# Gram products of a DLRM tower dealt to four 32-column strips of TensorE, with copies and folds by strip

**Profiler page.** How to read it: one execution, slowest core, us unless ns; L and a number is a source line. 1 busy time by engine, 2 the same in 40 slices (tenths; PEclk the granted TensorE clock), 3 DMA queues, 4 the chain that set the end, 5 groups by cost and what they waited for, 6 DMA issues and landing times.

```text
span 134.7 us, 3376 instructions
## 1 busy us (share of the span) xinstructions
PE 113.9 (85%) x1432; PEld 102.1 (76%) x1432; DVE 59.2 (44%) x133; ACT 62.3 (46%) x115; POOL 76.9 (57%) x79
## 2 busy tenths in 40 slices
PE   0009868849995969799999999999999999999993
PEld 0007556538873757789999999999999899999981
DVE  0073669479757595564558231310531834001111
ACT  4063399679886887265644322521046062230111
POOL 1878787878788878778777777877820000700000
PEclk9999999976999999999999999999999999999999
DMA  6799848858699844112222322211210100110000
GB/s 77 191 227 192 249 145 223 230 148 248 198 255 262 244 154 140 56 49 63 76 75 59 91 56 58 62 47 51 63 39 21 29 5 0 29 22 0 0 0 1
DMA packets 7409, 13.93 MB, mean 103 GB/s; under 512 B 2345, under 2 KB 3570, under 8 KB 7395
## 3 DMA queue, kind: packets, MB, share of 16 engines
q1 hardware_dynamic: 4867, 8.89, 25.7%
q0 software_dynamic: 2528, 4.83, 13.3%
HBM read 13.11 MB, written 0.00 MB: 97 GB/s over the span
## 4 chain that ended last, share of the span: by engine, by line
PE 73%; DMA 16%; issue 3%; ACT 3%; SPq 2%; DVE 1%
PE ps_gram L436 22%; DMA tab<-tbl 16%; PE ps_mlp L447 12%; PE ps_mlp L492 9%; PE ps_mlp L496 7%; PE ps_turn L422 7%; PE ps_mlp L443 4%; PE ps_mlp L470 4%; PE ps_gram L447 4%; SPq L220 2%; ACT hi L280 2%; PE ps_gram L443 1%; PE ps_turn L544 1%; PE ps_mlp L477 1%; DVE lo L361 1%
## 5 line engine op out<-in xcount | busy, mean ns | idle before, releaser
L245 POOL DMA_INDIRECT rows<-store,idx_sb x72 | 74.1, 1030 | 24.4 <-issue 21.6
L492 PE MATMUL ps_mlp<-hot,hi 125*128 125x512 f32 x64 | 19.8, 461 | 17.6 <-ACT hi L280 14.1
L436 PE MATMUL ps_gram<-fields_t 128*27 128x26 f32 x1024 | 30.5, 187 | 1.0 <-ACT fields_t L280 0.8
L436 PEld LDWEIGHTS ps_gram<-fields_t 128*27 128x27 f32 x1024 | 29.1, 105 | 2.9 <-issue 1.1
L492 PEld LDWEIGHTS ps_mlp<-hot,hi 125*128 125x128 f32 x64 | 13.6, 222 | 22.2 <-ACT hi L280 12.0
L358 DVE TENSOR_SCALAR hot<-bid,row_sb 125x512 fp32r<-125x512 int32 x48 | 20.4, 492 | 13.8 <-DMA bid<-lookup_ids 13.7
L447 PE MATMUL ps_mlp<-folded,w_folded_sb 128*128 128x128 f32 x72 | 18.8, 397 | 0.0
L447 PEld LDWEIGHTS ps_mlp<-folded,w_folded_sb 128*128 128x128 f32 x72 | 18.0, 329 | 0.0
L496 PE MATMUL ps_mlp<-hot,lo 125*128 125x512 f32 x64 | 16.7, 405 | 0.0
L280 ACT ACTIVATE fields_t<-ps_turn 128x64 f32<-128x64 f32 (+7 forms) x16 | 10.7, 773 | 12.1 <-PE ps_turn L422 12.0
L268 DVE COPY stage<-ps_gram 27x448 f32<-27x448 f32 (+1 forms) x9 | 5.3, 586 | 23.4 <-PE ps_gram L436 23.4
(11 more groups left out here) (33 smaller groups left out, 82.4 us busy)
## 6 DMA issues: line engine op xcount, KB each, us to landing
tab<-tbl SPq DMA_DIRECT2D x8, 448.0 KB
bid<-lookup_ids SPq DMA_DIRECT2D x8, 250.0 KB
rows<-store,idx_sb POOLq DMA_INDIRECT x72, 5.0
w_folded_sb<-w_folded SPq DMA_DIRECT2D x1, 768.0 KB, 15.8
w_sb<-w SPq DMA_DIRECT2D x1, 512.0 KB, 9.2
tab<-tbl SPq DMA_DIRECT2D x8, 52.0 KB
dense_sb<-dense_t SPq DMA_DIRECT2D x1, 256.0 KB, 15.9
wd<-w_dense_a SPq DMA_DIRECT2D x1, 256.0 KB, 5.3
```

The lines of the kernel that those rows point to most:

```text
L245: pool.indirect_dma_start(out=rows[:, m, :], out_offset=None, in_=store[:, :], in_offset=bass.IndirectOffsetOnAxis(ap=idx_sb[:, m:m + 1], ...
L436: last = nc.tensor.matmul(ps_gram[0:N, u % 2, s // GB, at:at + NJ], fields_t[:, u * UNIT + s, :], fields_t[:, u * UNIT + s, 1:N], start=Tr ...
L492: nc.tensor.matmul(ps_mlp[:, k % 2, :], hi[:, k % 2, c, :], hot[:, k % 2, c, :], start=(c == 0), stop=False)
```

**Old kernel.**

| what | value |
|---|---|
| median of 3 runs | 136.44 us (135.67 to 137.14) |
| span of the profiled execution | 134.7 us |
| TensorE matmul busy | 113.9 us (85%) |
| VectorE, ScalarE, GpSimd busy | 59.2, 62.3, 76.9 us |
| chain that ended last: gram steps | 22% of the span |
| chain that ended last: TensorE in all | 73% of the span |
| L436, gram matmuls | 1024 instructions, 30.5 us busy |

**Reference program.**

```python
e = jnp.stack([tbl_0[ids[:, 0]], ..., tbl_25[ids[:, 25]]], axis=1)
combined = jnp.concatenate([dense_features[:, None, :], e], axis=1)      # 512 x 27 x 128
interactions = jnp.einsum('bnd,bmd->bnm', combined, combined)            # 512 x 27 x 27
flat = interactions[:, _TRIU_I, _TRIU_J]                                 # 512 x 351
h = jnp.concatenate([dense_features, flat, r_dense_features], axis=1)    # 512 x 607
h = jnp.maximum(h @ W_top1 + b_top1, 0.0)                                # 607 -> 512
h = jnp.maximum(h @ W_top2 + b_top2, 0.0)                                # 512 -> 256
y = h @ W_top3
```

**Modification.** The product of example k of a unit goes to one of four strips of 32 array columns, that is to PSUM partitions 0, 32, 64 or 96; consecutive matmuls go to different strips. Two units fill one PSUM bank, four banks are used in turn, and VectorE or ScalarE copies out two units at a time, `stage` with one instruction over all four strips, `folded` with four instructions for each strip. `stage` now holds each strip's 32 examples of a tile on the strip's own partitions, so that each of the seven fold DMAs becomes four, of 32 examples each. Three of the seven parts of the last tile's fold went through GpSimd's queue before, one does now. PSUM is cleared once at the start, since the copies read five partitions of each strip that no matmul writes. The ids are placed in another order on the host, and the dense rows by four copies.

```diff
-GB = UNIT // 2
+QUADS = 4
+PER_QUAD = 16
+GROUP = QUADS * PER_QUAD
+GROUPS = BATCH // GROUP
+SUBS = GROUP // UNIT
+PER_SUB = UNIT // QUADS
+RUN = TILE // QUADS
+GROUP_TILES = TILE // GROUP
+GRAM_BUFS = 4
...
-POOL_PARTS = 3
+POOL_PARTS = 1
...
-        stage = sb("stage", [N, 2, LONG, TILE])
+        stage = sb("stage", [128, 2, LONG, RUN])
...
-        ps_gram = psum("ps_gram", [128, 2, 2, 512])
+        ps_gram = psum("ps_gram", [128, GRAM_BUFS, 512])
...
-            for q, row, n, c, cs, j, i in parts:
-                eng.dma_start(folded[32 * q + row:32 * q + row + n, c:c + cs, t * TILE:(t + 1) * TILE],
-                              stage[i:i + n, t % 2, j - SHORT - 1:j - SHORT - 1 + cs, :])\
-                    .then_inc(folded_parts, 16)
+            for g in range(QUADS):
+                for q, row, n, c, cs, j, i in parts:
+                    at = t * TILE + g * RUN
+                    eng.dma_start(folded[32 * q + row:32 * q + row + n, c:c + cs, at:at + RUN],
+                                  stage[32 * g + i:32 * g + i + n, t % 2, j - SHORT - 1:j - SHORT - 1 + cs, :])\
+                        .then_inc(folded_parts, 16)
...
+            e = int(g0 > 0) if v == GROUPS - 1 else v % 2
+            grams = ps_gram[32 * g0:32 * g1, v % GRAM_BUFS, 0:PER_QUAD * NJ].rearrange("p (b j) -> p j b", j=NJ)
+            copy(stage[32 * g0:32 * g1, t % 2, :, at:at + PER_QUAD], grams[:, SHORT:]).then_inc(staged[e], 1)
+            for g in range(g0, g1):
+                grams = ps_gram[32 * g:32 * g + 32, v % GRAM_BUFS, 0:PER_QUAD * NJ].rearrange("p (b j) -> p j b", j=NJ)
+                to = t * TILE + g * RUN + at
+                for q in range(QS):
+                    rows_q = CHUNKS * (q + 1)
+                    last = copy(folded[32 * q:32 * q + rows_q, :, to:to + PER_QUAD],
+                                grams[0:rows_q, CHUNKS * q:CHUNKS * (q + 1)])
             last.then_inc(spread[e], 1)
...
+            nc.vector.memset(ps_gram[:], 0.0).then_inc(gram_cleared, 1)
...
-                for s in range(UNIT):
-                    at = (s % GB) * NJ
-                    last = nc.tensor.matmul(ps_gram[0:N, u % 2, s // GB, at:at + NJ], fields_t[:, u * UNIT + s, :],
-                                            fields_t[:, u * UNIT + s, 1:N], start=True, stop=True)
...
+                for k in range(PER_SUB):
+                    at = (sub * PER_SUB + k) * NJ
+                    for g in range(QUADS):
+                        b = u * UNIT + g * PER_SUB + k
+                        last = nc.tensor.matmul(ps_gram[32 * g:32 * g + N, v % GRAM_BUFS, at:at + NJ],
+                                                fields_t[:, b, :], fields_t[:, b, 1:N], start=True, stop=True)
+                if sub == SUBS - 1:
+                    last.then_inc(gram_ready, 1)
```

More of the change, by code:

```diff
@@ L90, in spread_count @@
 def spread_count(t, e):
-    return PER_TILE // 2 * (t + 1) + (e == 0 and t == TILES - 1)
+    return GROUP_TILES // 2 * (t + 1) + (e == 0 and t == TILES - 1)
 ORDER = """
@@ L182, in tower @@
         gram_ready = sem("gram_ready")
+        gram_cleared = sem("gram_cleared")
         staged = [sem("staged_v"), sem("staged_a")]
@@ L256, in copy_turned, with spread_grams @@
             last.then_inc(turn_copied[n % 2], 1)
[L258 to L264, removed]
-            if t >= 2:
[L266 to L274, removed]
+        def spread_grams(eng, copy, v, g0=0, g1=QUADS):
+            eng.wait_ge(gram_ready, v + 1)
+            t, at = v // GROUP_TILES, v % GROUP_TILES * PER_QUAD
+            if t >= 2:
+                eng.wait_ge(s_fold[t - 2], 16 * len(PARTS) * QUADS)
+            e = int(g0 > 0) if v == GROUPS - 1 else v % 2
[8 more added lines that the diff above has]
+                                grams[0:rows_q, CHUNKS * q:CHUNKS * (q + 1)])
             last.then_inc(spread[e], 1)
@@ L332, in _ @@
                     copy_turned(act, copy, n)
-                if step == "gram" and n % 2 == 1:
-                    spread_grams(act, copy, n, int(n == UNITS - 1))
+                if step == "gram" and n % SUBS == SUBS - 1 and n // SUBS % 2 == 1:
+                    spread_grams(act, copy, n // SUBS, QUADS // 2 if n == UNITS - 1 else 0)
                 if step == "layer1" and n < TILES - 1 and m == M1 - 1:
@@ L338, in _ @@
                     act.wait_ge(l1_ready, n + m + 1)
-                    nc.scalar.activation(h1[:, n % 2, m, :], ps_gram[:, m // 2, m % 2, 0:TILE],
+                    nc.scalar.activation(h1[:, n % 2, m, :], ps_gram[:, m, 0:TILE],
                                          ACT.Relu, bias=b1_sb[:, m:m + 1]).then_inc(h1_last[1], 1)
@@ L378, in _ @@
             dve.wait_ge(s_dense, 16)
-            copy(fields_t[:, :, 0], dense_sb[:]).then_inc(dense_placed, 1)
+            for t in range(TILES):
+                block_t = slice(t * TILE, (t + 1) * TILE)
+                copy(fields_t[:, block_t, 0].rearrange("p (u q k) -> p q u k", q=QUADS, k=PER_SUB),
+                     dense_sb[:, block_t].rearrange("p (q u k) -> p q u k", q=QUADS, k=PER_SUB)).then_inc(dense_placed, 1)
             for step, n, m in SCHEDULE:
@@ L386, in _ @@
                     nc.vector.tensor_tensor(wd[:], wd[:], wd_b[:], ALU.add).then_inc(wd_ready, 1)
-                if step == "gram" and n % 2 == 0:
-                    spread_grams(dve, copy, n)
+                if step == "gram" and n % SUBS == SUBS - 1 and n // SUBS % 2 == 0:
+                    spread_grams(dve, copy, n // SUBS)
                 if step == "gram" and n == UNITS - 1:
-                    spread_grams(dve, copy, n, 0, 1)
+                    spread_grams(dve, copy, GROUPS - 1, 0, QUADS // 2)
                 if step == "layer1" and n == TILES - 1 and m % 2 == 0:
                     dve.wait_ge(l1_ready, n + m + 1)
-                    nc.vector.tensor_scalar(h1[:, n % 2, m, :], ps_gram[:, m // 2, m % 2, 0:TILE],
+                    nc.vector.tensor_scalar(h1[:, n % 2, m, :], ps_gram[:, m, 0:TILE],
                                             b1_sb[:, m:m + 1], 0.0, ALU.add, ALU.max).then_inc(h1_last[0], 1)
@@ L427, in gram @@
                     pe.wait_ge(lookup_copied, K)
-                    pe.wait_ge(dense_placed, 1)
-                if u >= 2:
-                    pe.wait_ge(spread[u % 2], u // 2)
+                    pe.wait_ge(dense_placed, TILES)
+                v, sub = u // SUBS, u % SUBS
+                if u == 0:
+                    pe.wait_ge(gram_cleared, 1)
+                if sub == 0 and v >= GRAM_BUFS:
+                    pe.wait_ge(spread[v % 2], (v - GRAM_BUFS) // 2 + 1)
                 copied(bank_of(u))
@@ L433, in gram @@
                     copied(bank_of(u) - 1)
-                for s in range(UNIT):
-                    at = (s % GB) * NJ
-                    last = nc.tensor.matmul(ps_gram[0:N, u % 2, s // GB, at:at + NJ], fields_t[:, u * UNIT + s, :],
-                                            fields_t[:, u * UNIT + s, 1:N], start=True, stop=True)
-                    if u == UNITS - 1 and s == GB - 1:
-                        last.then_inc(gram_ready, 1)
-                last.then_inc(gram_ready, 1)
+                for k in range(PER_SUB):
[6 more added lines that the diff above has]
+                    last.then_inc(gram_ready, 1)
             def layer1_dense(t, m, o):
@@ L455, in features @@
                 if t < TILES - 1:
-                    pe.wait_ge(s_fold[t], 16 * len(PARTS))
+                    pe.wait_ge(s_fold[t], 16 * len(PARTS) * QUADS)
                 else:
-                    pe.wait_ge(s_fold[t], 16 * (len(PARTS) - POOL_PARTS))
-                    pe.wait_ge(s_fold_pool, 16 * POOL_PARTS)
+                    pe.wait_ge(s_fold[t], 16 * (len(PARTS) - POOL_PARTS) * QUADS)
+                    pe.wait_ge(s_fold_pool, 16 * POOL_PARTS * QUADS)
             def layer2(t):
@@ L527, in _ @@
                     for i in range(M1):
-                        layer1_dense(n, i, ps_gram[:, i // 2, i % 2, 0:TILE])
+                        layer1_dense(n, i, ps_gram[:, i, 0:TILE])
                 if step == "layer1" and n == TILES - 1:
@@ L531, in _ @@
                         features(n)
-                    layer1_pairs(n, m, ps_gram[:, m // 2, m % 2, 0:TILE]).then_inc(l1_ready, 1)
+                    layer1_pairs(n, m, ps_gram[:, m, 0:TILE]).then_inc(l1_ready, 1)
                 if step == "layer2":
@@ L577 @@
             weights(q, row, n, c + e, j + e, i)
-    ids = np.asarray(inputs["ids"])
+    placed = np.arange(BATCH).reshape(TILES, QUADS, PER_TILE, PER_SUB).transpose(0, 2, 1, 3).ravel()
+    ids = np.asarray(inputs["ids"])[placed]
     begins = np.cumsum([0] + [VOCAB[f] for f in GATHERED[:-1]]).astype(np.int32)
```

**Effect.** Run time went up by 31.6%.

The changed kernel takes 179.86 us (median of 5 runs, 178.95 to 180.18), where the kernel before takes 136.44 us (median of 5 runs, 135.67 to 137.14): a ratio of 1.316, with a 95% interval from 1.310 to 1.322. It is 43.4 us slower. The profiled execution of the changed kernel is its fastest one, 178.95 us.

What follows compares the result with a forecast made beforehand. The prediction took the chain of fold DMA issues on SyncE's queue as the bound: last fold landed at 170 us, span end 181, plus 2 for the clock and 1.7 to measured time, about 184; forecast 183 us, range 164 to 195.

Steps and rivals of the forecast that it cites:

- The price of an issue: SyncE's queue: a fold DMA issue costs about 0.8 us whatever its bytes; 28 issues make 22.4 us a tile, was about 6.
- counter-case: SyncE's queue: quarter-sized transfers issue in about 0.2 us, folds stay near 6 us, kernel about 128 us; faster by over 1%: 0.06.
- this path: Two folds land at 109 us, a1/0 to g11 until 120, third fold 145, a2/0 and g15 148, last fold 170.
- the small copies into `folded` and the clearing of PSUM: Extra copies and PSUM clearing: said to stay beside the chain of folds, with nothing added to the sum.
- first fold: SyncE's queue: first fold started at 64.3 us before; faster grams bring its start to about 61 us.
- last fold landed: SyncE's queue, last tile: 24 issues of 0.8 us take 19 us after 148, so the fold lands at 170 us.
- The landing: Fold DMAs on SyncE's queue: two folds end at 106 us and the second lands at 109.
- A gram unit: TensorE: 1.87 us before, guessed at twice the speed; 16 units would give back about 15 us if nothing else ended later.
- The steps between the second landing and the third fold: TensorE, from a1/0 to the end of g11: 12.7 us before, now about 11, ending at 120 us.
- the tail: From the start of the last layer-1 steps to the end of the span: 11 us, from 170 to 181.
- The low clock: TensorE after the waits may start at its lower clock; 2 us allowed.
- the grams give back 8 us: In the case of cheap folds, near 6 us each, grams give back what the gathers allow, some 8 us.

**Why the prediction was right, and where its terms were off.**

**The main cause.** The change turned the 28 fold DMAs of the kernel into 112, since the examples of a tile now lie on four groups of partitions. Each issue holds SyncE's queue for about 0.8 us (median 780 ns, and 781 ns before), so a fold of a tile takes 22 us of that queue where it took about 6. Layer 1 waits for the folds: TensorE stood still for 48.3 us in four waits, and the kernel went from 136.44 to 179.86 us. With the folds split in this way and nothing else of the change, the kernel took 187.68 us; with the strips kept and the folds whole again it took 133.38 us. So the split accounts for the whole loss, and the rest of the change gave some of it back. Both runs moved two parts of the last fold between GpSimd's queue and SyncE's along with it; by estimate that is up to 6.2 us (8 issues of 0.78 us) of the 43.4, and no run shows it alone.

**The price of an issue hardly shrinks with its size.** The prediction argued this from the smallest part, whose issue cost 0.68 us for 2 KB, and it held. Its counter-case, issues of 0.2 us and a time of 128 us, did not come. With every fold DMA cut down to one run of 128 bytes the median issue was still 589 ns and the kernel took 165.18 us.

**The folds are chained, not only queued.** The fixed order of TensorE puts the first layer-1 step of the second tile ahead of the last two gram units of the third, and the first layer-1 step of the third tile ahead of the last gram unit of the fourth. So the third fold can't begin until the second has landed and TensorE has come to the end of the third tile's gram units, and the last one can't begin until the third has landed. The prediction had this path, and the trace shows it: the second fold landed at 106.2 us and the third began at 118.05; the third landed at 141.6 and the last began at 145.36. SyncE's queue issued nothing for 13.6 and for 5.5 us at these two joints, 19.1 us together. What another order would save of that was not run.

**Beside the path.** The prediction left the small copies into `folded` and the clearing of PSUM out of its sum. The chain that ended last holds neither of them, so this held for the changed kernel.

**The terms.** Predicted and measured moments, in us: first fold 61 and 59.4; second landed 109 and 106.2; third begins 120 and 118.05; third landed 145 and 141.6; last gram unit done 148 and 144.9; last fold landed 170 and 165.5; end of the span 181, with 2 more for the clock, and 177.1. With 1.7 us from the span to the measured time these terms add up to 184.7 us; the forecast was 183, and nothing in the prediction accounts for the difference. Two small terms were too large. The landing was taken as 2.5 to 3 us, as the DMAs on GpSimd's queue took it (2.0 to 3.9 us); on SyncE's queue it took 1.74, three times on this path. A gram unit was guessed at half its time, and undisturbed it took 0.74 us instead of 1.94, a factor of 2.6:

```profile
54.63 1.94 PE L436 MATMUL ps_gram<-fields_t 128*27 128x26 f32 x64 [0.83 <-ACT fields_t L280]
```

```profile
53.53 0.74 PE L455 MATMUL ps_gram<-fields_t 128*27 128x26 f32 x64 [0.83 <-ACT fields_t L290]
```

The steps between the second landing and the third fold were somewhat too small (11 us for 11.8), as was the tail (11.0 for 11.4).

**The low clock is there, and is small.** TensorE stood still from 72.7 to 83.5 us, and near the end of that wait its granted clock (the third number from the right) was 0.50, which is 1.2 GHz of the two levels:

```profile
78.00:84.00 6.00, 0.48 (x2) 0.51 (x3) 0.00 (x0) 0.00 (x0) 4.70 (x5) 0.50 0.26 63
```

In the kernel before it was 1.00 from 40 us on. The price shows in the first matmuls behind each wait on the chain: a pair of layer-1 matmuls took 0.81 us instead of 0.46 or 0.47 (twice), four transposing ones 0.85 instead of 0.44, the last gram unit 0.94 instead of 0.74, and the last 24 layer-1 matmuls 5.94 instead of 5.60. Added up, an estimate of 1.6 us, near the 2 us that were allowed. Without the strips a gram unit pays more there: with split folds and nothing else changed the last one took 3.13 us instead of 1.88.

**What the strips are worth.** The prediction had the grams give back 8 us if the folds stayed cheap. With the folds whole they gave 2.7 us (136.11 to 133.38), though the gram matmuls' busy time fell by 15.8 us. That step was too hopeful: it took the gathers as the next limit and left out the copies. Two units together now need 5.1 us of one engine, four copies into the stage and sixteen small ones, where two separate units before needed 1.6 us each, and the next copy of transposed rows stands behind them. TensorE's idle time ahead of gram steps grew from 1.0 to 10.8 us, and from 54 to 80 us its granted clock was 0.80 instead of 1.00. The Trainium skill, TensorEngine Tiling (Array Packing), PSUM Bottleneck, says that tiling speeds up TensorE but not the copies out of PSUM; the 10.8 us agree. In the changed kernel the stage copy is one instruction of 0.39 us, but the sixteen small copies take 3.45 us, so most of this remains there, hidden behind the folds.

**What to carry to other kernels.**

Before changing the layout of an intermediate, count the DMAs that rearrange it and multiply by the issue time of the smallest one in the trace, not by the bytes: here a product that ran 2.6 times as fast bought 84 more issues of 0.8 us. Then look at the program order for steps that must come before the next group of DMAs can begin, since those turn a busy queue into a chain with waits. And when products become faster by sharing an array, look at the copies that follow: an instruction for each strip costs 0.20 us even for 48 elements a partition.

**What the runs showed of the hardware.**

- Issue time on SyncE's queue depends little on the amount. The median was 781 ns for DMAs of seven shapes with runs of 512 bytes, 778 ns with four times as many runs of 128 bytes in each, 780 ns with as many runs as at first but of 128 bytes, and 589 ns with a single run.
- DMAs on GpSimd's queue landed later with many short runs. With the seven fold DMAs moving runs of 128 bytes instead of 512, four times as many and 132 bytes apart, their median landing went from 3.3 us to 6.7. In the changed kernel, where each DMA has a quarter of the runs (at most 78, of 128 bytes), they landed in 1.8 us, so the shortness alone doesn't do it. The Trainium skill, DMA: Bandwidth & Descriptors, Why small descriptors are slow (HBM only), says that transfers within SBUF don't suffer from small descriptors. The packet time of SyncE's queue, loads included, gives no sign against it (25.7% of the 16 engines' span before, 25.8% with the short runs); the landings from GpSimd's queue, 3.4 us later, do not agree. When SyncE's folds landed in these two kernels no view shows.
- Four strips of 27 columns overlap for fp32 products of 26 columns. Sixty-four matmul instructions, which make 32 products, took 0.74 us instead of 1.94, while one of them lasted 187 ns in the median in both kernels.
